# Queries and loop products as steps of the spans stage, relation weights on GpSimd

**Profile.** How to read it: one execution, slowest core, us unless ns; L and a number is a source line. 1 busy time by engine, 2 the same in 40 slices (tenths; PEclk the granted TensorE clock), 3 DMA queues, 4 the chain that set the end, 5 groups by cost and what they waited for, 6 DMA issues and landing times. The chain is left out here.

```text
span 1686.7 us, 24986 instructions
## 1 busy us (share of the span) xinstructions
PE 1419.4 (84%) x8020; PEld 1157.6 (69%) x8020; DVE 872.4 (52%) x2322; ACT 428.3 (25%) x988; POOL 772.2 (46%) x776
## 2 busy tenths in 40 slices
PE   1775987878777988889898899988999289999997
PEld 1554877767666767767676666654555289999997
DVE  4765544454455575655666655545643334434442
ACT  2322110002101222212322133332433033333332
POOL 1400677777777767667467651000150123333332
PEclk9877999989897999989999999986999589999999
DMA  6100433333344556655456552222366144445440
GB/s 210 55 1 17 110 109 106 110 104 103 101 117 140 177 164 191 186 156 177 130 171 192 166 165 88 91 75 75 112 197 211 37 140 142 146 141 155 153 120 11
DMA packets 112910, 213.01 MB, mean 126 GB/s; under 512 B 36224, under 2 KB 63120, under 8 KB 111760
## 3 DMA queue, kind: packets, MB, share of 16 engines
q0 software_dynamic: 40944, 98.72, 21.7%
q1 hardware_dynamic: 63648, 105.02, 18.3%
q10 hardware_dynamic: 8192, 7.64, 1.4%
HBM read 152.34 MB, written 60.00 MB: 126 GB/s over the span
## 5 line engine op out<-in xcount | busy, mean ns | idle before, releaser
L951 POOL DMA_INDIRECT kept_arena<-xn_rows,nodes_slot x605 | 603.1, 997 | 347.3 <-PE spans_psum_sum L1113 174.8
L1113 PE MATMUL spans_psum_sum<-kept_arena 128*128 128x128 f32 x2500 | 330.3, 291 | 52.9 <-DMA kept_arena<-xn_rows,nodes_slot 41.1
L1113 PEld LDWEIGHTS spans_psum_sum<-kept_arena 128*128 128x128 f32 x2500 | 318.0, 206 | 72.9 <-DMA kept_arena<-xn_rows,nodes_slot 46.0
L1258 PE MATMUL spans_psum_y<-spans_probs,spans_v 128*65 128x512 f32 x480 | 226.0, 553 | 4.6 <-ACT spans_y_T L1051 3.4
L1042 ACT ACTIVATE spans_probs<-spans_psum_score 128x512 f32<-128x512 f32 x240 | 129.9, 543 | 263.2 <-PE spans_psum_score L1247 175.9
L1758 PE MATMUL experts_psum_up<-experts_weights,experts_x_hi 128*128 x752 | 186.9, 332 | 1.2 <-DVE experts_x_lo L1804 1.2
L1670 POOL DMA_INDIRECT out<-experts_y_row,experts_token x47 | 75.0, 1596 | 223.9 <-ACT experts_y_row L1712 137.5
L1482 DVE TENSOR_REDUCE spans_neg<-spans_psum_max 128x1 f32<-128x512 f32 (+2 forms) x240 | 140.1, 619 | 54.9 <-PE spans_psum_max L1225 39.4
L1246 PE MATMUL spans_psum_score<-spans_q_both,spans_k_hi 128*128 128x512 f32 x240 | 142.2, 593 | 9.5 <-ACT spans_q_max L1046 9.5
L1347 DVE TENSOR_TENSOR kept_arena<-kept_arena,spans_psum_sum 128x256 f32 x125 | 52.8, 422 | 175.5 <-PE spans_psum_sum L1113 171.1
L1225 PE MATMUL spans_psum_max<-spans_k_hi,spans_q_both 128*128 128x512 f32 (+2 forms) x240 | 116.8, 544 | 22.6 <-DVE spans_neg L1482 17.8
(11 more groups left out here) (244 smaller groups left out, 2238.4 us busy)
## 6 DMA issues: line engine op xcount, KB each, us to landing
split_weights<-kept_arena SPq DMA_DIRECT2D x128, 266.5 KB
experts_weights<-split_weights SPq DMA_DIRECT2D x8, 4264.0 KB, 13.9
kept_arena<-expert_weights SPq DMA_DIRECT2D x64, 266.5 KB
kept_arena<-xn_rows,nodes_slot POOLq DMA_INDIRECT x625
experts_x_row<-expert_rows POOLq DMA_DIRECT2D x47, 130.5 KB, 3.5
expert_rows<-kept_arena SPq DMA_DIRECT2D x8, 652.5 KB, 10.6
xn_rows<-kept_q_all SPq DMA_DIRECT2D x4, 640.0 KB, 3.9
token_rows<-spans_late_h ACTq DMA_DIRECT2D x4, 512.0 KB, 3.6
```

The costliest lines, as they stand in the source:

```text
L951: pool.indirect_dma_start(out=rows[:, s, e, :], out_offset=None, in_=keep["xn_rows"], in_offset=bass.IndirectOffsetOnAxis(ap=slots[g % SLO ...
L1113: ins = nc.tensor.matmul(p_sum[:, k * P:(k + 1) * P], rows[:, s, e, k * P:(k + 1) * P], hot[:, g % 2, e, :, :].rearrange("p b w -> p (b w) ...
L1258: nc.tensor.matmul(p_y[0:HD + 1, start:BANK], v[:, m % NKV, i, :], probs[:, i % 2, start:BANK], start=i == 0, stop=i == span_steps(j) - 1) ...
```

**Starting point.**

| | us |
|---|---|
| median of 3 runs | 1692.94 (1683.56 to 1694.0) |
| the profiled execution, its own time | 1688.37 |
| its span | 1686.7 |
| last operation of the rows stage (vector engine, context) | 158.1 |
| first matmul of the spans stage / first sum of gathered rows | 168.8 / 171.8 |

**Task.**

```python
xn = layernorm(x)
W = einsum('rb,bio->rio', comp, basis)                      # 8 relations from 4 bases
agg = segment_sum(einsum('ni,rio->nro', xn, W)[src, etypes], dst)
gnn = agg + xn @ loop_weight + bias_param
q, k, v = elu(xn @ Wq.T) + 1, elu(xn @ Wk.T) + 1, xn @ Wv.T  # 8 heads of 32
context, k_sum = k.T @ v, k.sum()                           # by head
mix = (q @ context) / max(q @ k_sum, 1e-6) @ Wproj.T + bproj
x = x + gnn + mix
x = x + ffn(layernorm(x))                                   # causal attention, 2 of 8 experts
```

**Change tried.** The rows stage computes only keys, values and context, in a ring of three PSUM banks, and the context products run two tiles behind. Queries and loop products become steps of the spans stage: `query_weights` loads and splits the other half of the dense weights, `row_turn` turns and splits the rows of a tile once more, `query` multiplies them and adds the loop term to the residual. The planner gets durations for them, and the attention's preparation starts when queries and mixing are both done. GpSimd makes the edge weights in the rows stage, ahead of its first 20 gathers. Memsets of the spans stage move into its `setup` step, the ring of slots goes from 7 to 6.

```diff
-RING, SLOT_RING = 4, 7
+RING, SLOT_RING, ROWS_RING = 4, 6, 3
 # rows stage, GpSimd
-            nc.gpsimd.memset(edge_weight[:, :, :], 0.0).then_inc(pool_ready, 1)
             nc.gpsimd.memset(totals[:, :, :, :], 0.0).then_inc(pool_ready, 1)
+            pool.wait_ge(types_loaded, 32)
+            for r in range(RELS):
+                for b in range(BASES):
+                    i = r * BASES + b
+                    share = edge_weight[:, :, b] if r == 0 else same[i % 2][:, :]
+                    if r and i >= BASES + 2:
+                        pool.wait_ge(same_step, i - BASES - 1)
+                    nc.gpsimd.tensor_scalar(share, typ[:, :], float(r), comp[:, i:i + 1], ALU.is_equal, ALU.mult).then_inc(share_ready, 1)
+                    if r:
+                        pool.wait_ge(share_ready, i + 1)
+                        nc.gpsimd.tensor_tensor(edge_weight[:, :, b], edge_weight[:, :, b], share, ALU.add).then_inc(same_step, 1)
+            pool.wait_ge(prep, 4)
+            nc.gpsimd.partition_all_reduce(worst[:, :], extremes[:, :], P, bass.bass_isa.ReduceOp.max).then_inc(worst_found, 1)
             pool.wait_ge(xn_stored, 16 * STORES)
             for g in range(RING): ...                        # the first 20 gathers
-            pool.wait_ge(extremes_ready, 1)
-            nc.gpsimd.partition_all_reduce(...)
 # rows stage, TensorE
-            for n in range(TILES):
-                ...
-                chunk(s, 0, 2 * s, kv_done)
-                if n + 1 < TILES:
-                    transposes(n + 1, 1 - s)
-                ...
-                chunk(s, 1, 2 * s + 1, ql_done)
-                if n:
-                    context_products(n - 1)
+            for n in range(TILES + 2):
+                if n < TILES:
+                    pe.wait_ge(lo_ready, n + 1)
+                    keys_and_values(n)
+                if n + 1 < TILES:
+                    transposes(n + 1, (n + 1) % 2)
                 if n >= 2:
+                    context_products(n - 2)
 # rows stage, vector engine
-            def weigh(r): ...
-                nc.vector.tensor_tensor(residual[:, n, :], residual[:, n, :], ql[:, C:2 * C], ALU.add)
-                nc.vector.scalar_tensor_tensor(q_all[:, n, :], ql[:, 0:C], 0.0, q_exp[:, s, :], ALU.max, ALU.add).then_inc(ql_ready, 1)
-                if n >= 2 and n % 2 == 0 and n // 2 <= RELS:
-                    weigh(n // 2 - 1)
-            flag_work()
+                if n == TILES - 2:
+                    flag_work()
 # the planner
+    "query_weights": [("act", 1.0), ("dve", 1.15)],
+    "row_turn": [("pe", 0.27), ("act", 0.4), ("dve", 0.45)], "query": [("pe", 1.45), ("act", 0.85), ("dve", 0.9)],
+    queries = [("query_weights",), ("row_turn", 0)]
+    for n in range(TILES):
+        queries += ([("row_turn", n + 1)] if n + 1 < TILES else []) + [("query", n)]
-            needs = [("attend", at[0] - 1)] if at[0] else []          # turn_q
+            needs = [("query", at[0])] + ([("attend", at[0] - 1)] if at[0] else [])
-    streams = [ahead, sums, mixing, pieces, main]
+    streams = [ahead, sums, queries, mixing, pieces, main]
-            if not stream or (stream is ahead and mixing):
+            if not stream or (stream is ahead and (mixing or queries)):
 # spans stage, TensorE (before: pe.wait_ge(proj_loaded, 32) at its start, now ahead of mix(0))
+            def row_turn(n):
+                if n:
+                    pe.wait_ge(lo_ready, n)
+                for k in range(K2):
+                    ins = nc.tensor.transpose(p_max[0][:, k * P:(k + 1) * P], q_all[:, n, k * P:(k + 1) * P], ident)
+                ins.then_inc(rows_turned, 1)
+            def query(n):
+                if n == 0:
+                    pe.wait_ge(wv_lo_ready, 1)
+                else:
+                    pe.wait_ge(query_ready, n)
+                pe.wait_ge(lo_ready, n + 1)
+                s = n % 2
+                split_product(nc, p_max[1][:, :], ...).then_inc(query_done, 1)
             def turn_q(n):
+                pe.wait_ge(query_ready, n + 1)
 # spans stage, vector engine (ScalarE: the rounded copy, Relu and Exp, as in the rows stage before)
+            def query(n):
+                dve.wait_ge(query_exp, n + 1)
+                nc.vector.tensor_tensor(residual[:, n, :], residual[:, n, :], p_max[1][:, C:2 * C], ALU.add)
+                nc.vector.scalar_tensor_tensor(q_all[:, n, :], p_max[1][:, 0:C], 0.0, q_exp[n % 2], ALU.max, ALU.add).then_inc(query_ready, 1)
```

More of the change, by code:

```diff
@@ L198, in stage_rows @@
                               "rows", "slots", "slot_filled", "gathered"))
-        q_all = xn
-        dense = m.sb("dense", [P, K2, 4 * C])
-        w_hi, w_lo = m.sb("w_hi", [P, K2, 4 * C], F32R), m.sb("w_lo", [P, K2, 4 * C], F32R)
+        dense = m.sb("dense", [P, K2, 2 * C])
+        w_hi, w_lo = m.sb("w_hi", [P, K2, 2 * C], F32R), m.sb("w_lo", [P, K2, 2 * C], F32R)
         x_hi, x_lo = ([m.sb(f"x_{x}{s}", [P, K2, P], F32R) for s in range(2)] for x in ("hi", "lo"))
-        k_exp, q_exp, k_row = m.sb("k_exp", [P, 2, C]), m.sb("q_exp", [P, 2, C]), m.sb("k_row", [P, 2, C])
-        v_row = m.sb("v_row", [P, 2, K2, P + 1])
+        k_exp, k_row = m.sb("k_exp", [P, ROWS_RING, C]), m.sb("k_row", [P, ROWS_RING, C])
+        v_row = m.sb("v_row", [P, ROWS_RING, K2, P + 1])
         typ, dst, first = m.sb("typ", [P, COLUMNS], I32), m.sb("dst", [P, COLUMNS], I32), m.sb("first", [P, GROUPS], I32)
-        same, comp, limits = m.sb("same", [P, COLUMNS]), m.sb("comp", [P, RELS * BASES]), m.sb("limits", [P, 2, GROUPS])
+        same, comp, limits = [m.sb(f"same{s}", [P, COLUMNS]) for s in range(2)], m.sb("comp", [P, RELS * BASES]), m.sb("limits", [P, 2, GROUPS])
         heads = m.sb("heads", [P, P + 4])
@@ L213, in stage_rows @@
         psum_t = [m.ps(f"t{s}") for s in range(2)]
-        banks = [m.ps(f"bank{s}") for s in range(4)]
+        banks = [m.ps(f"bank{s}") for s in range(ROWS_RING)]
         psum_c = [m.ps(f"context{k}") for k in range(K2)]
@@ L218, in stage_rows @@
         x_loaded = [m.sem(f"x_loaded{s}") for s in range(2)]
-        dense_loaded, comp_loaded, edges_loaded, bases_loaded = (m.sem(n) for n in ("dense_loaded", "comp_loaded", "edges_loaded", "bases_loaded"))
+        dense_loaded, edges_loaded, bases_loaded = (m.sem(n) for n in ("dense_loaded", "edges_loaded", "bases_loaded"))
         stats_step, std_ready, xn_ready, xn_stored = (m.sem(n) for n in ("stats_step", "std_ready", "xn_ready", "xn_stored"))
-        dense_hi, dense_lo, pool_ready, same_step = (m.sem(n) for n in ("dense_hi", "dense_lo", "pool_ready", "same_step"))
+        dense_hi, dense_lo, pool_ready, share_ready, same_step = (m.sem(n) for n in ("dense_hi", "dense_lo", "pool_ready", "share_ready", "same_step"))
         transposed, hi_ready, lo_ready = (m.sem(n) for n in ("transposed", "hi_ready", "lo_ready"))
-        kv_done, ql_done, relu_done, k_exp_ready, q_exp_ready = (m.sem(n) for n in ("kv_done", "ql_done", "relu_done", "k_exp_ready", "q_exp_ready"))
-        kv_ready, ql_ready, context_done = (m.sem(n) for n in ("kv_ready", "ql_ready", "context_done"))
-        prep, extremes_ready, worst_found = (m.sem(n) for n in ("prep", "extremes_ready", "worst_found"))
+        kv_done, relu_done, k_exp_ready = (m.sem(n) for n in ("kv_done", "relu_done", "k_exp_ready"))
+        kv_ready, context_done, types_loaded = (m.sem(n) for n in ("kv_ready", "context_done", "types_loaded"))
+        prep, worst_found = (m.sem(n) for n in ("prep", "worst_found"))
         block = ctx.enter_context(nc.Block())
@@ L243, in _ @@
                              xn[:, i * share:(i + 1) * share, :]).then_inc(xn_stored, 16)
-            for tensor, name in ((typ, "type_T"), (dst, "dst_T")):
-                sp.dma_start(tensor[:, :], t[name]).then_inc(edges_loaded, 16)
+            sp.dma_start(dst[:, :], t["dst_T"]).then_inc(edges_loaded, 16)
             sp.dma_start(first[:, :], t["first_targets"].partition_broadcast(P)).then_inc(edges_loaded, 16)
@@ L278, in hi @@
                 nc.scalar.activation(x_hi[s][:, :, :], psum_t[s][:, 0:C].rearrange("p (k c) -> p k c", k=K2), ACT.Copy).then_inc(hi_ready, 1)
[L280 to L283, removed]
             hi(0, 0)
             for n in range(TILES):
-                s = n % 2
+                s = n % ROWS_RING
                 if n + 1 < TILES:
-                    hi(n + 1, 1 - s)
+                    hi(n + 1, (n + 1) % 2)
                 act.wait_ge(kv_done, n + 1)
[L291 to L297, removed]
+                if n >= ROWS_RING:
+                    act.wait_ge(kv_ready, n - ROWS_RING + 1)
+                nc.scalar.activation(k_exp[:, s, :], banks[s][:, 0:C], ACT.Relu, scale=-1.0).then_inc(relu_done, 1)
+                act.wait_ge(relu_done, n + 1)
+                nc.scalar.activation(k_exp[:, s, :], k_exp[:, s, :], ACT.Exp, scale=-1.0).then_inc(k_exp_ready, 1)
             act.wait_ge(bases_loaded, 16 * BASES)
@@ L311, in transposes, with keys_and_values @@
```

(104 more changed lines are left out.)

39 lines of the change are left out of this document (14 added, 25 removed).

**Outcome.** Slower: a run takes 3.5% more time than it did.

The changed kernel takes 1751.9 us, median of four runs (1748.05 to 1754.71), against 1693.21 us beside it: 1.035 times as long, 95% interval 1.032 to 1.039. The forecast was 1670 us, faster.

A forecast was written before the change was run, and what follows sets the result against it. The vector engine was taken to pace the rows stage, with GpSimd perhaps ending it after the change; 40 us less there, about 18 given back in the spans stage, some 22 us gained: 1670 us, 8 times in 10 between 1642 and 1696.

The forecast's parts named there:

- 40 us won in the rows stage: Rows stage: its end, set perhaps by GpSimd, would come near 118 us, 40 less than before.
- 18 lost in the spans stage: Spans stage: the returning queries would give back 15 to 20 us, taken as about 18 in the sum.
- the price of GpSimd's operations: Rows stage, GpSimd: 0.9 us a comparison, 1.7 an addition; 32 and 28 give about 77 us from about 14 us on.
- 15 to 20 us given back in the spans stage: Spans stage: queries cost TensorE 35 to 40 us, idle time fills most before it is nearly full; 15 to 20 us lost.
- TensorE's added time: Spans stage: 20 products with two transposes, about 1.7 us a tile, 35 to 40 us of TensorE.
- the shorter rows loop: Rows stage: less weighing and half the products gone, 3.3 to 4 us a tile; TensorE leaves near 105 to 112 us, not 157.
- The vector engine did pace the loop: Rows stage before the change: the vector engine's weighing sets the pace; TensorE idles 30.5 us of the window's first 120.
- the shift of the spans stage's start carried to the end: After the spans stage's loss, the rest of the rows stage's gain carries to the end, some 22 us.
- The way to be slower: Rows stage: GpSimd averages 2.5 us an operation, stage ends near 185 us, time about 1730 us; slower by over 1% had 0.12.

**Why the prediction was wrong.**

The forecast was 1670 us, 40 us won in the rows stage and 18 lost in the spans stage. Measured were 1751.9 us, 59 us slower: 23 lost in the rows stage and 40 in the spans stage ahead of the attention, 4 won back behind.

**The main cause: the weights take GpSimd 134 us, and the rows stage waits for them.** The failed step is the price of GpSimd's operations: 0.9 us for a comparison and 1.7 for an addition, 77 us in all, worked out from a memset's 0.87 ns an element. Measured were 2.40 us for a comparison (2.96 for the four that write with a stride) and 1.84 for an addition, 4.4 us for a pair from start to start. So the addition was priced nearly right, and the comparison was not: 50 of the 54 us that the two took beyond their price are the comparisons'. What makes a comparison slow (its second operation, the product, or the integers that it reads) was not tried. GpSimd was done at 147 us instead of 91, its reduction and the 20 gathers behind it took until 179, where the stage was to end at 118, and the spans stage began at 187 instead of 163 us. TensorE had finished all but one tile's context at 104 us. With the weights alone put back on the vector engine the spans stage began at 142 us and the kernel took 1704.0 us (1.009 times the kernel before, 1.006 to 1.013), a span 48 us shorter than with the change. With the weights alone moved, queries left where they were, the spans stage began at 186 us again, at 1711.4 us (1.013, 1.009 to 1.017).

The Trainium skill's GPSIMD Engine Reference, section "Engine selection", calls one-input work on GpSimd roughly line-rate. For this comparison with a product behind it, from integers, the trace does not agree: 2.40 us for 625 elements, where the vector engine's comparison alone took 0.48. The Trainium skill's GPSIMD Engine Reference, section "Performance versus the Vector engine", gives an addition of 2048 elements 4497 ns; in proportion that is an estimate of 1.4 us for 625, and the trace has 1.84, with one input and the output at a stride.

**The second step that failed: 15 to 20 us given back in the spans stage.** It was 40. TensorE's added time was sized well (35 to 40 us forecast, 36 measured). What failed is that its idle time would take half of it: TensorE idled 31 us ahead of the attention before the change and 34 after. The 28 groups that are summed ahead of the attention come in at the pace of the gathers, five of 1.25 us from start to start (the prediction read the pace as five times 0.97 us, which is a gather's duration). The change's fixed order of steps puts two queries between most sums, and once four; GpSimd then waits for TensorE, 3.45 us a group and once 23.2 us, of which a stop of TensorE by 10.4 us, behind a load of weights in the stage's setup step, is a part. Such waits came to 49 us, where they had been 1. With the queries left out of the computation, this part took 172 us instead of 213, and the kernel 1712.8 us. With one query to a sum, it took 201 us: the order is worth 12 us there, 6 at the end of the span. In that order TensorE was busy 29.6 us longer than before the change, so the 28 us that remain are its added work as far as the busy times tell; no run tried that by itself.

**A step that hid the trade.** The prediction credited the shorter rows loop to both moves. The weights were two thirds of it. With them gone from the vector engine, the loop with queries and loop products in place was through at 121 us, with half of the products at 104, against 157 before. But the stage's end did not move with those 17 us, as GpSimd set it: the spans stage began at 186 us with the queries in the rows stage and at 187 without them. Only with the weights on the vector engine did moving the queries pay there (142 us instead of 163), and even so it cost 41 us where they went. That is most of the reason why the two moves cost more together than one by one: the span grew by 21.5 us with the weights alone moved, by 11.8 with the queries alone moved, and by 59.5 with both.

**What held.** The vector engine did pace the loop, TensorE left it at 104 us (105 to 112 forecast), and the shift of the spans stage's start carried to the end. The way to be slower was also named, GpSimd at 2.5 us an operation and the stage's end near 185 us; it measured 2.2 us an operation (134 us by 60), and its last gather ended at 179. That rival's time, 1730 us, was 22 us low: beside the 27 us of a later stage's end it left some 10 for the queries, which took 40.

**What to carry to other kernels.**

Price an operation from a row of that operation on the engine that is to run it: the price from a memset was within a tenth for the addition and too low by 2.7 times for the comparison, and nothing in the memset's row told the two apart. Where no such row exists, the range has to be wide enough for both. An engine with idle time in front of a later duty (here the first gathers) is not free: what is put there delays that duty. (Weighing behind the gathers was not tried; from 63 us on, 134 us of it would end near 197, an estimate from these rows, and later still than the 147 measured.) And before work is moved into another stage's idle time, ask whose pace that stage keeps; work that makes the pacing engine wait costs time, however idle the engine that does the work.

**What was not expected of the hardware.**

While GpSimd weighs, some of the vector engine's operations take about twice as long. Its normalizing, one SBUF tensor in and one out, took 0.765 us instead of 0.408, and TensorE's first product came 6.3 us later (41.0 instead of 34.7 us). Before and after, by line, the first 120 and 125 us:

```profile
L360 DVE TENSOR_SCALAR kept_q_all<-kept_residual,proj_mv,proj_rstd 128x256 f32<-128x256 f32 x20 | 6.5, 408 | 0.0
```

```profile
L360 DVE TENSOR_SCALAR kept_q_all<-kept_residual,proj_mv,proj_rstd 128x256 f32<-128x256 f32 x20 | 13.8, 765 | 0.0
...
L372 DVE CAST proj_base_f<-proj_first 128x125 f32<-128x125 int32 x1 | 0.8, 766 | 0.0
...
L376 DVE TENSOR_TENSOR proj_work_g<-proj_limits,proj_base_f 128x125 f32<-128x125 f32 x1 | 0.3, 292 | 0.0
```

With the weights back on the vector engine the normalizing took 6.55 us for all 20 again. The cast went from 0.22 to 0.77 us, while a subtraction of two SBUF tensors of 125 elements stayed at 0.29. A product of two SBUF tensors of 20 elements went from 0.18 to 0.64 us, while two such products just ahead of it stayed at 0.18 (20 to 42 us, the changed kernel, vector engine alone):

```profile
23.75 0.18 DVE L163 TENSOR_TENSOR proj_work<-proj_var_eps,proj_rstd 128x20 f32<-128x20 f32 x1
23.96 0.18 DVE L164 TENSOR_TENSOR proj_work<-proj_work,proj_rstd 128x20 f32<-128x20 f32 x1
24.18 0.67 DVE L165 TENSOR_SCALAR proj_work<-proj_work 128x20 f32<-128x20 f32 x1
24.88 0.64 DVE L166 TENSOR_TENSOR proj_rstd<-proj_rstd,proj_work 128x20 f32<-128x20 f32 x1
```

The Trainium skill's GPSIMD Engine Reference, section "Specifications", says that GpSimd shares its SBUF interfaces with the vector engine and contends with operations in a two-port mode or with two SBUF inputs. For operations with two SBUF inputs the trace agrees in part: one product was slowed, two others and the subtraction were not. For those with one input the rows do not show the mode, so they neither bear the rule out nor speak against it. The slower operations did not lengthen this kernel's rows stage, which GpSimd ended: TensorE was through at 104 us and the last gather at 179.
